# A new instruction order and bank layout in a first stage of graph convolution, attention and routing, and a first group of the third stage taken tile by tile

### What does this kernel compute?

```python
x = x + L0_gnn(layernorm(x), adj)             # adj @ (x @ W) + b
x = x + L0_ffn(layernorm(x))                  # below
x = x + L1_gnn(layernorm(x), adj)             # D^-1/2 adj D^-1/2 @ (x @ W) + b
x = x + L1_ffn(layernorm(x))                  # 6 experts of three layers, top 2 kept

def L0_ffn(x):
    h = rmsnorm(x, ln1)
    q, k, v = rope(h @ wq.T), rope(h @ wk.T), h @ wv.T      # 4 heads of 32, 2 kv heads
    att = softmax(causal(q @ k.T / sqrt(32)))
    x = x + (att @ v) @ wo.T
    flat = rmsnorm(x, ln2)
    tp, ti = top_k(softmax(flat @ router_w.T), 2)
    tp = tp / (tp.sum(-1) + 1e-9)
    out = sum over the 2 chosen e: tp_e * ((silu(flat @ w1[e].T) * (flat @ w3[e].T)) @ w2[e].T)
    return x + out
```

### What was edited?

In the first stage the bank numbers of most products are dealt out anew, with the waits that follow from it, and the calls in the four `body` lists are put into another order: on GpSimd k is rotated before q; on ScalarE the copy of V for the attention product (`vd`) goes to the next step's start, and `flat_` and `etop_` change places around `hi`; on VectorE the router's small operations are dealt out anew, with `ssum` and `car` a step later; on TensorE the degree product comes first, the projections of k come before those of q, and the scores no longer wait for `vd`. The warm products get other places and waits. At the seam of the second and third stages the first group's two graph products, their copy and `x3` are no longer done on whole groups after the last blocks, but per tile of 128 tokens inside blocks 128 to 133, in bank 0, with the copy on VectorE; its statistics and f3 follow at blocks 134 and 137, the transposes of f3 at block 138, and the filling products around them go from 8 and 2 to 2.

```diff
-            B_DEG, B_GNNT, B_GNN, B_HT, B_V = 7, 1, 4, 5, 5
-            B_PQ, B_PQS, B_PK, B_PKS = 3, 7, 2, 1
-            B_PRT, B_Y = (2, 3), (0, 1)
-            B_YT, B_WO, B_F2T, B_LOGITS, B_RANK = 3, 2, 2, 1, 0
+            B_DEG, B_GNNT, B_GNN, B_HT, B_V = 1, 3, 5, 1, 2
+            B_PQ, B_PQS, B_PK, B_PKS = 2, 5, 1, 3
+            B_PRT, B_Y = (6, 7), (4, 5)
+            B_YT, B_WO, B_F2T, B_LOGITS, B_RANK = 6, 3, 2, 4, 1
@@ stage 1, GpSimd body
                         sc(0, but_last(g[2]), p[2])
                         sc(1, but_last(g[2]), p[2])
+                        kr(g[0])
                         qr(g[0])
-                        kr(g[0])
@@ stage 1, ScalarE body
+                        vd(g[1])
                         tT_(g[0])
                         f2Tc(g[2])
-                        flat_(g[2], p[2])
                         exp(g[1])
                         hp_(g[0])
                         prTc(g[1])
+                        etop_(g[2])
                         hi(g[0])
-                        etop_(g[2])
+                        flat_(g[2], p[2])
                         f_(g[0])
                         wh_(g[0])
                         yTc(g[1])
-                        vd(g[0])
                         ssq(g[1])
@@ stage 1, VectorE body, new order
                        st0(g[0]); mv0(g[0]); var0(g[0]); f2_(g[2]); ssum(g[3]); xn_(g[0])
                        ssv_(g[2]); mask(g[1]); den_(g[3]); max_(g[1]); degc(g[0]); nmax(g[1]); car(g[3])
                        x1_(g[0]); st1(g[0]); mv1(g[0]); var1(g[0]); carb(g[2]); lg_(g[2]); top_(g[2])
                        rec_(g[3]); nmr_(g[0]); topi_(g[2]); topf_(g[2]); oh_(g[2]); sel_(g[2]); dtop_(g[2])
                        gate(g[3]); wl_(g[1]); rk(g[2]); ohr_(g[2]); slotf_(g[2]); base(g[2]); slot(g[2], p[2])
                        z_(g[2]); lo(g[0]); rden_(g[1]); yn_(g[1]); ks(g[0]); kc(g[0]); qc(g[0]); qs(g[0])
@@ stage 1, TensorE, scores
                             pe.wait_ge(at["qr"], g + 1)
                             pe.wait_ge(at["kr"], g + 1)
-                            pe.wait_ge(at["vd"], g + 1)
+                            if exists(g - 1):
+                                pe.wait_ge(at["rden"], g)
+                                pe.wait_ge(at["yn"], g)
+                            if exists(g - 1):
+                                pe.wait_ge(at["yTc"], g)
+                            if exists(g - 1):
+                                pe.wait_ge(at["prTc"], g)
@@ stage 1, TensorE body, new order without the warm products
                        deg_(g[0]); gnnT(g[0]); f2T_(g[2]); gnn(g[0]); logits(g[2]); prT_(g[1]); rank(g[2]); hT(g[0])
                        y(g[1]); pks(g[0]); pk(g[0]); yT_(g[1]); pq(g[0]); pqs(g[0]); wo_(g[1]); v(g[0]); scores(g[0])
@@ stage 2, VectorE, block_of
+                            if isinstance(k, int) and 0 <= k - AHEAD - 1 < TG:
+                                t = k - AHEAD - 1
...
+                                V.tensor_copy(tT[:, t, :], banks[0][:, P:2 * P]).then_inc(tile_tT if t < TG - 1 else at["tT"], 1)
+                            if isinstance(k, int) and 0 <= k - AHEAD - 2 < TG:
+                                x3_tile(k - AHEAD - 2)
                             V.tensor_tensor(xT_lo[:, (u - 1) % 2, :], banks[0][:, 0:P], xT_hi[:, (u - 1) % 2, :].bitcast(f32), ALU.subtract).then_inc(lo_done, 1)
@@ stage 2, TensorE, called in block_of ahead of the block's transpose
+                    def first_group(t):
...
+                        if 0 <= t < TG:
+                            T.matmul(banks[0][:, P:2 * P], xn[:, t, :], adjt[0][:, t, :], start=True, stop=True).then_inc(tile_aT if t < TG - 1 else at["aT"], 1)
+                        if 1 <= t <= TG:
+                            T.matmul(banks[0][:, 2 * P:3 * P], tT[:, t - 1, :], gw[:, :], start=True, stop=True).then_inc(tile_gnn if t < TG else at["gnn"], 1)
@@ stage 2, VectorE, work ahead
                         elif k == LOOPED + 14:
-                            add1(1, 1)
-                        elif k == LOOPED + 15:
-                            st0(1)
-                        elif k == LOOPED + 16:
-                            mv0(1)
-                            var0(1)
-                        elif k == NBLK + 3:
-                            x3(0, 0)
                             st1(0)
                             mv1(0)
                             var1(0)
+                        elif k == LOOPED + 15:
+                            add1(1, 1)
+                        elif k == LOOPED + 16:
+                            st0(1)
+                        elif k == LOOPED + 17:
+                            f3_(0)
+                        elif k == LOOPED + 18:
+                            mv0(1)
+                            var0(1)
@@ end of stage 2, TensorE
-                        if isinstance(k, int) and k == NBLK:
-                            pe.wait_ge(prepared, 8)
-                            pe.wait_ge(lo_done, NBLK)
-                            aT(0, 0)
-                        elif isinstance(k, int) and k == NBLK + 1:
-                            pe.wait_ge(prod_done, NBLK - 1)
-                            gnn(0)
+                        if isinstance(k, int) and k == NBLK + 2:
+                            f3T(0)
                     fill_up(8)
                     blocks(pe, block_and_first, 4)
-                    fill_up(8)
+                    fill_up(2)
                     sweep(pe, body)
```

More of the change, by code:

```diff
@@ L1004, in pks, with pk @@
                                 pe.wait_ge(at["yn"], g)
+                            project(g, 1, B_PQS, at["pqs"])
+                    def pk(g):
+                        if g is not None:
+                            pe.wait_ge(at["lo"], g + 1)
+                            if first(g):
+                                pe.wait_ge(dve_w, 9)
+                            project(g, 2, B_PK, at["pk"])
+                    def pks(g):
+                        if g is not None:
+                            pe.wait_ge(at["lo"], g + 1)
+                            if first(g):
+                                pe.wait_ge(dve_w, 9)
                             project(g, 3, B_PKS, at["pks"])
@@ new lines, in warm4, with warm3 @@
+                    def warm4(g):
+                        if exists(g - 2):
+                            pe.wait_ge(at["f2Tc"], g - 1)
+                        elif exists(g - 1):
+                            pe.wait_ge(at["vd"], g)
+                        T.matmul(banks[2][:, 0:2 * P], ident, cst[:, 0:2 * P], start=True, stop=True)
+                    def warm3(g):
+                        if exists(g + 1):
+                            pe.wait_ge(at["degc"], g + 2)
+                        T.matmul(banks[1][:, 0:2 * P], ident, cst[:, 0:2 * P], start=True, stop=True)
@@ new lines, in warm1, with warm7, warm5 @@
+                    def warm1(g):
+                        if exists(g + 1):
+                            pe.wait_ge(router.sem, router.at("lg", g + 1))
+                        elif exists(g + 2):
+                            pe.wait_ge(at["mask"], g + 3)
+                        T.matmul(banks[4][:, 0:2 * P], ident, cst[:, 0:2 * P], start=True, stop=True)
+                    def warm7(g):
+                        T.matmul(banks[1][:, 0:2 * P], ident, cst[:, 0:2 * P], start=True, stop=True)
+                    def warm5(g):
+                        T.matmul(banks[5][:, 0:2 * P], ident, cst[:, 0:2 * P], start=True, stop=True)
@@ L1137, in warm2 @@
[L1137 to L1156, removed]
+                            pe.wait_ge(at["kc"], g + 3)
+                        elif exists(g):
+                            pe.wait_ge(router.sem, router.at("rk", g))
+                        T.matmul(banks[1][:, 0:2 * P], ident, cst[:, 0:2 * P], start=True, stop=True)
@@ L1508, in body @@
                         rstd1(g[2])
+                        if isinstance(g[1], int) and g[1] == 1:
+                            rstd0(1)
                         gt(0, g[0], p[0])
@@ L1621, in body @@
                         rb(1, g[1])
-                        hi(g[0], p[0])
+                        hi(later(g[0], 1), p[0])
                         ra(4, g[1])
@@ L1631, in body @@
                         ep_(g[0])
-                    def block_and_first(k, u):
-                        block_of(k, u)
-                        if isinstance(k, int) and k == NBLK + 1:
-                            tT_(0)
-                    blocks(act, block_and_first, 3)
+                    blocks(act, block_of, 3)
+                    hi(0, 0)
                     S.preload_act_table(ACT.Exp)
@@ L1686, in _, with x3_tile @@
                     dve.wait_ge(padded, 1)
+                    def x3_tile(t):
+                        if t == 0:
+                            dve.wait_ge(at["xb"], 1)
+                        if t < TG - 1:
+                            dve.wait_ge(tile_gnn, t + 1)
```

(13 more changed lines are left out.)

173 lines of the change are left out of this document (79 added, 94 removed).

### Where does the old version spend its time?

How to read it: one execution, slowest core, us unless ns; L and a number is a source line. 1 busy time by engine, 2 the same in 40 slices (tenths; PEclk the granted TensorE clock), 3 DMA queues, 4 the chain that set the end, 5 groups by cost and what they waited for, 6 DMA issues and landing times.

```text
span 1055.6 us, 26507 instructions
## 1 busy us (share of the span) xinstructions
PE 966.1 (92%) x6782; PEld 762.9 (72%) x6783; DVE 719.1 (68%) x3066; ACT 577.6 (55%) x1499; POOL 461.5 (44%) x458
## 2 busy tenths in 40 slices
PE   5888888888888876999999999998999999999998
PEld 4677776777777755999999999985555555555564
DVE  4678776767777745755545545656888888888864
ACT  2676566566666552555555555543555555555554
POOL 2256666655665657600201000126556655665510
PEclk9999999899999888999999999998999999999999
DMA  4411111111111003322222222213334333433432
GB/s 169 127 38 42 38 41 41 37 40 35 40 37 37 24 27 92 102 62 60 75 67 70 65 62 60 74 48 95 101 99 159 120 103 107 160 105 102 125 115 80
DMA packets 88607, 81.32 MB, mean 77 GB/s; under 512 B 26894, under 2 KB 81568, under 8 KB 86256
## 3 DMA queue, kind: packets, MB, share of 16 engines
q1 hardware_dynamic: 78624, 62.21, 18.9%
q0 software_dynamic: 8784, 18.16, 5.4%
q10 hardware_dynamic: 1152, 0.39, 0.1%
HBM read 57.46 MB, written 23.27 MB: 76 GB/s over the span
## 4 chain that ended last, share of the span: by engine, by line
PE 37%; issue 12%; POOL 9%; DVE 2%; ACT 1%; POOLq 0%; another core or an unknown queue 0%; DVEq 0%; ACTq 0%
PE bank L2107 12%; PE bank L2092 9%; POOL expert_rows L1479 7%; PE bank L2115 4%; PE bank L2239 3%; PE bank L2231 2%; PE bank L2207 2%; PE bank L2099 1%; POOL rs_c L1497 1%; PE bank L2146 1%; POOL xb_c L1489 1%; PE bank L2135 1%; DVE base_all L1818 1%; ACT h L1551 0%; DVE st_d L1826 0%
## 5 line engine op out<-in xcount | busy, mean ns | idle before, releaser
L1479 POOL DMA_INDIRECT expert_rows<-slots_out,slot_c x128 | 140.1, 1094 | 104.4 <-DVE ys L1706 72.7
L1698 DVE TENSOR_TENSOR prod<-bank,act 128x342 f32<-128x342 f32 x136 | 70.0, 515 | 106.1 <-ACT act L1534 105.1
L362 POOL DMA_INDIRECT slots_in<-flat,slot_now x120 | 121.1, 1009 | 37.6 <-issue 37.4
L2092 PE MATMUL bank<-w_sb,prodT 128*128 x816 | 118.6, 281 | 1.3 <-DVE ys L1706 0.7
L1534 ACT ACTIVATE act<-bank 128x342 f32<-128x342 f32 x136 | 62.1, 457 | 96.4 <-PE bank L2107 94.1
L2092 PEld LDWEIGHTS bank<-w_sb,prodT 128*128 128x128 f32 x816 | 101.6, 191 | 8.5 <-issue 6.5
L2107 PE MATMUL bank<-w_hi,xT_hi 128*128 x272 | 99.0, 364 | 0.0
L2231 PE MATMUL bank<-h,ew 128*128 128x512 f32 x192 | 97.6, 605 | 0.0
L2107 PE MATMUL bank<-w_hi,xT_lo 128*128 x272 | 87.1, 320 | 0.0
L2107 PE MATMUL bank<-w_lo,xT_hi 128*128 x272 | 86.6, 318 | 0.0
L2207 PE MATMUL bank<-f_hi,ew_hi 128*128 128x512 f32 x96 | 66.0, 688 | 7.3 <-ACT h L1551 6.7
(11 more groups left out here) (314 smaller groups left out, 2567.5 us busy)
## 6 DMA issues: line engine op xcount, KB each, us to landing
gate_bc<-gates_dram SPq DMA_DIRECT2D x16, 1536.0 KB
xs<-slots_in SPq DMA_DIRECT2D x136, 64.0 KB
slots_out<-ys SPq DMA_DIRECT2D x68, 128.0 KB
base_all<-in_x SPq DMA_DIRECT2D x16, 256.0 KB
out<-ob SPq DMA_DIRECT2D x16, 256.0 KB
w_lo<-in_w SPq DMA_DIRECT2D x1, 2736.0 KB, 9.9
adjt<-in_adj_t SPq DMA_DIRECT2D x32, 64.0 KB, 2.3
slots_in<-flat,slot_now POOLq DMA_INDIRECT x128
```

The costliest lines, as they stand in the source:

```text
L362: G.indirect_dma_start(out=slots_in, out_offset=bass.IndirectOffsetOnAxis(ap=slot_now0[p][:, n:n + 1], axis=0), in_=flat[p][:, n // 2, :], ...
L1479: G.indirect_dma_start(out=rows[p][:, n, :], out_offset=None, in_=slots_out[0:filled(g) * P, :], in_offset=bass.IndirectOffsetOnAxis(ap=sl ...
L1698: V.tensor_tensor(prod[:, u % 2, 0:HIDP], banks[3 + u % 2][:, 0:HIDP], act1[:, u % 2, :], ALU.mult).then_inc(prod_done, 1)
L2092: last = T.matmul(banks[7][:, 0:C], prodT[:, u % 2, n * P:(n + 1) * P], w2_sb[:, bass.ds(e * (KC * C) + n * C, C)], start=n == 0, stop=n = ...
```

### How fast was the old version?

| what | value |
|---|---|
| time, median of three runs | 1055.31 us (1054.36 to 1073.51) |
| time of the profiled execution / its span | 1057.87 us / 1055.6 us |
| busy: TensorE, its weight loads | 966.1 us (92%), 762.9 us (72%) |
| busy: VectorE, ScalarE, GpSimd | 719.1 us (68%), 577.6 us (55%), 461.5 us (44%) |
| chain that ended last: TensorE, issue, GpSimd | 37%, 12%, 9% of the span |
| mean granted TensorE clock | 0.968 of full speed |
| GpSimd scatters of stage 1 (L362) | 1009 ns each |
| GpSimd gathers of stage 3 (L1479) | 1094 ns each |

### What happened to the run time?

New time over old: 0.9733, so faster.

The changed kernel takes 1028.25 us (median, 1025.12 to 1033.57) against 1055.35 us: a ratio of 0.9733, with a 95% interval from 0.9692 to 0.9774. The profiled execution of it took 1027.87 us, with a span of 1026.0 us; the mean granted TensorE clock went from 0.968 to 0.986.

The account below looks back on a forecast made before the run. The prediction took no engine as full and a loop of waits as bounding each first-stage step, with GpSimd's gathers carrying the waits after the seam. Sum: 1055 - 25 - 3 = 1027 us; predicted 1028 us, range 1014 to 1050.

Parts of the forecast that it names:

- 25 us in the first stage: First stage: 1.8 us less per step over about 14 of the 16 steps, 25 us in all.
- 3 us at the seam of the second and third: Seam of stages two and three: gathers 4 to 5 us earlier, blocks 1 to 2 us longer, 3 us reaching the end.
- the scores would run in the gap ahead of the first scatter: First-stage step: without the wait for V's copy, the scores can run in the 1.3 us before the first scatter.
- xn would then be last: End of a first-stage step: xn, done at 254.95, is then last, and the degree products fit into the gap.
- the loop would close 2.4 us earlier: First-stage loop of waits: it could close 2.4 us earlier per step, before 0.6 us is taken off.
- the later flat would make two scatters and both rotations slip: First stage: flat is made later on ScalarE, so two scatters and both rotations slip; part of the 0.6 us taken off.
- the scatters would meet the degree and graph products too: First stage: scatters now meet these products, whose 2.05 us already hold a stall; part of the 0.6 us taken off.
- of the 2.4 us 1.8 would be left: First-stage step: 2.4 us less 0.6 us for the later flat and the scatters' new meeting leaves 1.8 us.
- about 14 of 16 steps would gain 1.8 us: First stage: the 1.8 us counted over about 14 of the 16 steps, giving 25 us.
- the tile-wise first group would free GpSimd's gathers 4 to 5 us earlier: Seam: gathers start right after the blocks, 4 to 5 us earlier, less 1 to 2 us of block growth; 3 us at the end.

### Why was the prediction right in its time, and where its terms were wrong?

Forecast were 1028 us (the sum itself came to 1027), made of 25 us in the first stage and 3 us at the seam of the second and third; measured were 1028.25 us. That the total held so closely is luck, because two wrongly sized terms make up for each other, and the cause of the larger one was not in the forecast: the first stage gave 18.8 us, the stretch behind the blocks 11.2 us, and the blocks took 0.4 us more. (These are the two profiled spans, 29.6 us apart; the medians are 27.1 us apart.)

**The main cause.** The first stage is faster because TensorE's granted clock no longer falls in nearly every step. Before, the 64 score products dripped: a scatter of GpSimd started beside them, some 44 products went at once, and the rest came with pauses, in 3.2 to 3.5 us altogether. From the last of them on the clock was at half, 1.2 GHz, for 3.41 us in a step of 23.85 us. It fell so in 11 of 15 steps, and after the change, where the scores take 0.91 us, in 3; its mean over 220 to 240 us of the stage rose from 0.92 to 0.98. Four things show that this, and not the clear score products as such, is the gain:
- A step of before in which the scores drip for 3.24 us, but the clock stays at 1.00, takes 21.93 us; the same step of the changed kernel, with scores of 0.91 us and a clock of 1.00, takes 21.93 us. The first four steps, which had no fall of the clock before, became 1.3 us longer in sum, the eleven others 21.0 us shorter. (In the first two of the four no scatter stood beside the scores before either, so only the other two bear on the drip: 21.61 and 21.93 us before, 21.24 and 21.93 us after.)
- With the filling products of the changed kernel cut from 256 to 16 columns, so that scores stay clear at 0.91 us and the clock falls (to 0.75 in the mean), the kernel took 1059.1 us, as much as before the change (ratio 1.0006, 0.9958 to 1.0053). The clock is lower there than the 0.92 of before, so this shows that the gain hangs on the clock, not how much of it.
- With one call of GpSimd moved in the kernel before, so that no scatter starts beside the scores, the scores took 0.91 us, and the kernel gained 1.1% (0.6 to 1.6%) only: TensorE then paused for 2.5 us elsewhere in the step, and the clock fell within that pause. Its times followed the clock, 1039.4 us at a mean of 0.979 and 1053.9 us at 0.956.
- With that call moved and the pause filled with five products that compute nothing, the clock stayed at 1.00, the step was 21.4 to 21.7 us, and the kernel took 1033.4 us, ratio 0.9776 (0.9750 to 0.9803), with all banks and all other orders as before. These two kernels differ by the five products alone, and VectorE's wait of 2.1 us, which had made the pause, is in both.

The Trainium skill, page "TensorE: Matmul & The Clock Gate", section "HAM oscillation — how this bites in real kernels", tells of a kernel whose TensorE pauses once per tile and so begins every tile at the lower clock, and reckons the penalty as the time at the low clock times one half. By that rule 3.41 us at half clock would cost an estimated 1.7 us per step. The traces here come near it: 23.9 us with the fall and 21.9 us without it are 2.0 us apart.

Point by point:

- *That the scores would run in the gap ahead of the first scatter, once they no longer wait for V's copy: right.* 64 products took 0.91 us in all groups but the last, where a scatter started 0.11 us behind their start and they took 3.31 us; before, they took 3.2 to 3.5 us in all groups but the first two (0.9 us) and the last (2.2 us). With V's copy and its wait put back alone the scores took 3.3 us again, and the kernel 1103 us.
- *That xn would then be last, the degree products would fit ahead of it, and the loop would close 2.4 us earlier: right.* From the end of the rotations to the first graph products it was 4.93 us before and is 2.62 us now, and these start 0.14 us behind xn's end.
- *That the later flat would make two scatters and both rotations slip: right, and part of why the 2.4 us did not show.* Two scatters wait 3.38 us for flat, and k's rotation starts behind them 1.1 us after its inputs are ready, so that q's starts some 0.5 us late.
- *That the scatters would meet the degree and graph products too, whose 2.05 us already hold a stall from them: wrong as a reading.* The 2.05 us were the half clock; at full clock the same products took 1.13 us before the change too, with two scatters within 2 us of their start. The forecast never looked at the granted clock of the stretch, where 0.50 stood for 3.41 us behind the scores.
- *That of the 2.4 us 1.8 would be left, 0.6 us being lost to the two points above: wrong in its working.* At full clock, where the rotations' end and the graph products were 4.67 us apart before and are 2.62 us apart now, the step is 21.93 us in both kernels, so all of these 2 us go elsewhere in the step. In the changed kernel the transposes of the normalised rows share a bank with the rank product and wait 1.1 us for its reading, and from there the rotations end 1.0 us later, half of it by the scatters ahead of k's rotation. What a step gained, 1.9 us, is the clock.
- *That about 14 of 16 steps would gain 1.8 us: wrong in the count and so in the size.* Eleven steps gained 1.9 us each; the first four lost 1.3 us in sum, and the first group's scores start 0.9 us later, which leaves 18.8 us.
- *That the tile-wise first group would free GpSimd's gathers 4 to 5 us earlier, lengthen the blocks by 1 to 2 us, and give 3 us at the end: right for what it looked at, too small as a whole.* From the last block's copy to the first gather it is 2.9 us less, and the blocks are 0.4 us longer, so 2.5 us. Missed was the second group's power `rstd0` (the 1 us call on GpSimd that makes its first normalisation's factors), which the change puts ahead of the gathers instead of behind four of them, in lines that the diff above leaves out: the next group's gathers come another 5.8 us sooner. With this one call put back alone the changed kernel took 1034.2 us (ratio to before 0.9795 against 0.9733), some 6 us more, and GpSimd waited 6.0 us again. In the stretch of that wait TensorE's clock was 0.72 before the change, 0.57 with the call put back, and is 1.00 in the changed kernel; how much of the 5.8 us is the clock was not told apart.
- The seam's part of the change alone, on the first stage of before, took 0.9952 of the time (0.9921 to 0.9984), 2 to 8 us, while its trace shows 10.6 us behind the blocks. Its first stage ended 2.7 us later than in the trace of before, and what the seam is worth in the whole is known no better than these 2 to 8 us. Why the rest of the third stage is 2.5 us shorter is open.

Open: why the scores stop behind some 44 products when a scatter starts beside them. The profile says "issue", that is no wait that it can show. Open too: why two early steps of before kept the clock through the same drip, and why the clock falls in three steps of the changed kernel, whose scores are as clear as in the others.

### What carries over to other kernels?

When a stretch of TensorE is slow, read the granted clock of that stretch before putting its long products down to a stall: a product that takes nearly twice its usual time beside a pause of the engine can be the clock, as the 2.05 us against 1.13 us were here. Where the clock is at stake, a gain on a wait counts only if TensorE's pause is gone from the step and not moved; here one call moved on GpSimd together with five idle products gave in stage one as much as the whole new order with new banks. And where two stages meet, list every call that the change moved in the in-order queue of the engine that bounds the next stage, the small ones too: one power of 1 us gave about 6 us.

### What did the runs show of the hardware?

- Indirect DMAs that start on GpSimd within about 0.3 us of a run of 64 small score products (32x64) stop it behind some 44 of them and stretch it from 0.91 us to 3.2 to 3.7 us; where one starts 1.3 us behind their start, all 64 are already done. The larger projection products (128x512) took their 0.39 to 0.50 us each beside two scatters.
- TensorE's clock fell to 1.2 GHz behind a stretch of 2.86 us in which it was busy for 1.52 us with 52 small products, though in an early step it stayed at 2.4 GHz through one with 1.50 us and 53 products; it fell within a standstill of 2.5 us, too. Eight products a step that compute nothing, 256 columns each, kept it at 2.4 GHz in most steps and were worth 31 us of 1059 against the same products of 16 columns.
- One and the same program's time follows that clock: the kernel with one call of GpSimd moved took 1039.4 us at a mean clock of 0.979 and 1053.9 us at 0.956.
